# Row maxima of an attention's first group computed inside the projection stage

## Chip, cores and metric

One core of one Trainium2 chip runs the whole program. The metric is the device time of one execution in microseconds; the time of a kernel is the median of its runs. The engines are TensorE (PE), VectorE (DVE), ScalarE (ACT), GpSimd (POOL) and SyncE (SP), which issues most DMAs.

## What is computed

Two layers over x of 4 x 1024 tokens and 128 features, in float32. Each is an attention block with 16 heads of 8 features, then a mixture of 8 experts of which each token uses 2:

```python
x = x + _L0_attn_a_ref(_layernorm(x, axis=-1), ...)     # q, k, v, o with LoRA
x = x + _L0_ffn_ref(_layernorm(x, axis=-1), ...)
x = x + _L0_attn_b_ref(_layernorm(x, axis=-1), ...)     # k and v from a GELU latent, with biases
x = x + _L0_ffn_ref(_layernorm(x, axis=-1), ...)
# inside an attention, for each sequence and head:
scores = jnp.where(causal, jnp.einsum('bhqd,bhkd->bhqk', q, k) / jnp.sqrt(HEAD_DIM), -jnp.inf)
ctx = jnp.einsum('bhqk,bhkd->bhqd', jax.nn.softmax(scores, axis=-1), v)
```

## The kernel before

The program is one sequence of stages, each a block of hand-ordered instruction lists, one per engine, that meet only at semaphores: `project` and `attention` of layer a ("pa", "aa"), closing, routing, experts, and the same for layer b ("pb", "ab"). A block starts when every engine has finished the one before.

**`project`** walks over 8 chunks of 512 tokens. DVE normalizes (`begin`, `finish`, two and one chunks ahead), PE transposes (`turn`, L267) and ACT copies the result to xnT (`copy`, L272). PE then makes q (n = 2c) and k (n = 2c + 1), L407, and v (L413); in layer b also a latent through GELU (L395, L431) from which k (L404) and v come. Each of q and k is cut into three bfloat16 parts: ACT writes the first (L440, L442), DVE the remainder, called "rest" (L480), ACT the second (L449), POOL the third (L507). SP stores the parts to DRAM as rows of 8 products, ten DMAs for a chunk (L530). There are four part buffers, so ACT's first part of chunk c waits until the stores of chunk c - 2 have landed. Before chunk 4's stores, SP issues the 16 loads that bring the parts of group 0 (four heads of one sequence) back to SBUF as qL, kL, qS, kS (`load_group`, L347). At the end SP waits for all stores. PSUM's eight banks are used as two each for transposes, q/k, v and latents.

**`attention`** works on 16 groups. The exact row maximum of the scores is found ahead of the exponentials: PE fills banks of scores with the large products ("maxima", 18 steps of 2 banks, L803 to L834, in a ring of 3 banks) and DVE reduces each bank (L942) into `ways`, then joins them (L949). Steps 0 to 4 belong to the first half of the queries (across, below twice, diagonal twice), 5 to 17 to the second (past 8 times, across, below twice, diagonal twice). POOL cuts the maxima into three parts (`cut_max`, L706 to L712), PE turns them into rows (`turn_max`, L848), ACT copies (L756), and SP sends them into rows of qS (L637). Scores (L859, L863) then already have the maximum subtracted; ACT takes the exponential (L772), POOL masks the diagonal (L736), PE multiplies by v (L881). The maxima of group g + 1 are made within the loop body of group g, in the order that `BODY` writes out; those of group 0 are made in a stretch of their own ahead of the loop. SP's list in attention begins with the two loads of group 1, then the first send, then the weights that later stages need (`later`, L648, among them w1 and w2 of 2 MB each, in layer a only), then per group the second send, stores and loads. PE waits for the first send ahead of unit 0 and for the second ahead of unit 4.

Of the kernel before, what the change touches and what calls it, by code (L numbers as in the profile page):

```python
# [5 lines left out]
ALU = mybir.AluOpType  # L6
ACT = mybir.ActivationFunctionType
AX = mybir.AxisListType
F32 = mybir.dt.float32
# [172 lines left out]
class Norm:  # L182
# [3 lines left out]
    def __init__(self, nc, ctx, tag, x, xn, xnT, ident, one_and_half):  # L186
# [9 lines left out]
        self.bank = [ctx.enter_context(nc.psum_tensor(f"{tag}_xT{i}", [P, CH], F32)) for i in range(2)]  # L196
# [64 lines left out]
    def turn(self, pe, c):  # L261
        nc = self.nc
        self.wait_xn(pe, c + 1)
        if c >= 2:
            pe.wait_ge(self.copied, c - 1)
        for i in range(4):
            last = nc.tensor.transpose(self.bank[c % 2][:, i * P:(i + 1) * P], self.xn[:, 4 * c + i, :], self.ident[:])  # L267
        last.then_inc(self.turned, 1)

    def copy(self, act, c):  # L270
        act.wait_ge(self.turned, c + 1)
        self.nc.scalar.activation(self.xnT[:, c * CH:(c + 1) * CH], self.bank[c % 2][:], ACT.Copy).then_inc(self.copied, 1)  # L272
# [77 lines left out]

def project(nc, tag, x, xn, xnT, ident, one_and_half, x_in, results, v_sb, k, loaded, wq, wk,
            wv, bq, bk, bv, latent, spent):
# [6 lines left out]
    with ExitStack() as ctx:  # L359
# [3 lines left out]
        qk_bank, v_bank, l_bank = ps("qk"), ps("v"), ps("l")  # L363
# [3 lines left out]
        norm = Norm(nc, ctx, tag, x, xn, xnT, ident, one_and_half)  # L367
# [4 lines left out]
        l_ready, l_done = sem("l_ready"), sem("l_done")  # L372
        spent += norm.sems + (adder.sems if adder else [])
        spent += [qk_ready, first_done, rest_done, second_done, third_done, *stored[0], *stored[1],
                  v_ready, v_copied, l_ready, l_done]
# [11 lines left out]
        def _(pe):  # L387
            norm.turn(pe, 0)
            for c in range(N):
                pe.wait_ge(norm.copied, c + 1)  # L390
                src = xnT[:, c * CH:(c + 1) * CH]
                if latent:
                    if c >= 2:
                        pe.wait_ge(l_done, c - 1)
                    nc.tensor.matmul(l_bank[c % 2][0:64, :], latent["wkd"][:], src, start=True,  # L395
                                     stop=True).then_inc(l_ready, 1)
# [14 lines left out]
                for k in range(4):  # L411
                    left = gl[c % 2][:, k * P:(k + 1) * P] if latent else xnT[:, c * CH + k * P:c * CH + (k + 1) * P]
                    last = nc.tensor.matmul(v_bank[c % 2][:, k * P:(k + 1) * P], left, wv, start=True, stop=True)  # L413
                last.then_inc(v_ready, 1)
                if c + 1 < N:
                    norm.turn(pe, c + 1)

        @block.scalar
        def _(act):
# [4 lines left out]
            for c in range(N):  # L424
                if adder and c + 3 < N:
                    adder.scale(act, c + 3)
                if latent:
                    act.wait_ge(l_ready, c + 1)
                    if c >= 2:
                        act.wait_ge(v_ready, c - 1)  # L430
                    nc.scalar.activation(gl[c % 2][:], l_bank[c % 2][0:64, :], ACT.Gelu,  # L431
                                         bias=latent["bkd"][:, 0:1]).then_inc(l_done, 1)
# [22 lines left out]
        def _(dve):  # L455
# [9 lines left out]

            begin(0)
            begin(1)
            norm.finish(dve, 0)
            for c in range(N):
                if c + 2 < N:  # L470
                    begin(c + 2)
                if c + 1 < N:
                    norm.finish(dve, c + 1)
                for s in range(2):
# [8 lines left out]
                if bv is not None:  # L483
# [4 lines left out]
                                            ALU.add).then_inc(v_copied, 1)  # L488

# [21 lines left out]
        def _(sp):  # L511
            for c in range(adder.buffers if adder else 0):
                adder.load(sp, c)
            for c in range(N):
                if c == 4:
# [72 lines left out]
def attention(nc, tag, v_sb, results, k, loaded, later, later_in, spent):  # L588
# [6 lines left out]
    with ExitStack() as ctx:  # L595
# [5 lines left out]
        ways = [sb(f"ways{i}", [P, ROWG, SLOTS, 4, WAYS], F32) for i in range(2)]  # L601
        mx = [sb(f"mx{i}", [P, ROWG, SLOTS * 4], F32) for i in range(2)]
# [10 lines left out]
        v_set = sem("v_set")  # L613
        ring_ready, ring_free = sem("ring_ready"), sem("ring_free")
        joined, chain, cut_done = sem("joined"), sem("chain"), sem("cut_done")
        ways_set, m_loaded = sem("ways_set"), sem("m_loaded")
# [73 lines left out]
        def _(pool):  # L690

            for s in spent:
                nc.gpsimd.sem_clear(s)
            spent[:] = [v_set, ring_ready, ring_free, joined, chain, cut_done, ways_set, m_loaded, st_ready, st_free,
                        sel_done, pv_done]

# [88 lines left out]
        def _(pe):  # L785
            def maxima(par, step, at, bank):

                what, half, i, s = STEPS[step]
                q, kk, first = qL[par], kL[par], half * CH
                rows = [slice(64 * r, 64 * r + LROWS) for r in range(ROWG)]  # L790
                all64 = [slice(64 * r, 64 * r + 64) for r in range(ROWG)]
                out = [ring[(bank + r) % RING] for r in range(ROWG)]
                tiles = [o[:].rearrange("p (t k) -> p t k", t=4) for o in out]
                mask = [k["mask"][a, :].unsqueeze(1) for a in all64]
# [5 lines left out]
                if what == "past":  # L800
                    for r in range(ROWG):
                        free(r)
                        nc.tensor.matmul(out[r][:], q[rows[r], half, s, i * P:(i + 1) * P], kk[rows[r], s, 0:CH],  # L803
                                         start=True, stop=True).then_inc(ring_ready, 1)
                elif what == "across":
                    for t in range(SLOTS):
                        for r in range(ROWG):
                            if t == 0:
                                free(r)
                            mm = nc.tensor.matmul(out[r][:, 256 * t:256 * (t + 1)], q[rows[r], half, t, 2 * P:3 * P],  # L810
                                                  kk[rows[r], t, first:first + 2 * P], start=True, stop=True)
                            if t == SLOTS - 1:
                                mm.then_inc(ring_ready, 1)
                elif what == "below":
                    for r in range(ROWG):
                        free(r)
                        nc.tensor.matmul(out[r][:, 0:P], q[rows[r], half, s, P:2 * P], kk[rows[r], s, first:first + P],
                                         start=True, stop=True)
                    for r in range(ROWG):
                        nc.tensor.matmul(out[r][:, P:CH], q[rows[r], half, s, 3 * P:4 * P],  # L820
                                         kk[rows[r], s, first:first + 3 * P], start=True,
                                         stop=True).then_inc(ring_ready, 1)
                else:
                    for r in range(ROWG):
                        free(r)
                        nc.tensor.matmul(tiles[r], k["pick"][all64[r], 0, :], mask[r].broadcast_to([64, 4, P]),
                                         start=True, stop=False, skip_group_check=True)
                    for r in range(ROWG):
                        nc.tensor.matmul(tiles[r][:, :, 64:P], k["pick"][all64[r], 1, :],
# [806 lines left out]
```

## Time and profile before

| | us |
|---|---|
| median of 3 runs | 1685.37 (1684.28 to 1686.11) |
| profiled execution, its own time | 1688.23 |
| its span | 1686.5 |
| PE busy | 1383.3 (82%) |
| DVE busy | 1093.1 (65%) |
| ACT busy | 866.6 (51%) |
| POOL busy | 712.1 (42%) |
| mean granted clock of PE | 0.888 |

Spans are read from the start of the profiled execution. Layer a's projection lies at about 15 to 96 us, its attention at 96 to 540; layer b's at about 828 to 925 and 925 to 1370. In a timeline row stand the start, the duration, the engine, line and operation with what it writes and reads, the number of instructions merged, and in brackets how long the engine had been idle and what released it. "SPq" rows are the issuing of DMAs, not their data. The granted clock is given as a share of 2.4 GHz, so 0.50 is 1.2 GHz.

### The profile page before, as it was taken

Reading aid. Unit: us, or ns where it says so; the run is one execution under the profiler, and the core shown is the slowest. Engines: PE = TensorE matmul, PEld = TensorE weight load, DVE = VectorE, ACT = ScalarE, POOL = GpSimd, SP = SyncE. Lnnn points to the kernel's source line nnn. Section 1 sums busy time; section 2 is a strip of 40 time slices with the busy share of each in tenths; the row PEclk is TensorE's granted clock in tenths of the full one; section 3 lists DMA queues with packets and bytes.
Section 4 is the critical chain, followed back from the end, with each engine's and each line's share of the span. In section 5 each row is a group of like instructions: output and inputs, shape, how many; then the busy total and the mean of one; then the engine's idle time right before and its main releaser. Section 6 shows DMA issues by size and latency. Waiting matters only on the chain. (4 is left out here: it accounts for less than half of the span.)

```text
span 1686.5 us, 40321 instructions
## 1 busy us (share of the span) xinstructions
PE 1383.3 (82%) x12204; PEld 760.6 (45%) x12205; DVE 1093.1 (65%) x2447; ACT 866.6 (51%) x1382; POOL 712.1 (42%) x1373
## 2 busy tenths in 40 slices
PE   4459999999997659889475899999999956598982
PEld 2213433334332538777332343433433335387771
DVE  6468898888883862222373888888888736622223
ACT  2307777777776013333243377777777730233333
POOL 6502322223222627777564122322322236377774
PEclk9859999999999659999776699999999985599996
DMA  4952222222214201111368122221212141011116
GB/s 133 312 198 78 78 62 68 69 65 64 72 58 105 65 17 48 50 52 50 85 229 289 33 72 68 62 75 57 73 62 68 48 126 49 10 51 51 50 50 163
DMA packets 146064, 143.87 MB, mean 85 GB/s; under 512 B 21136, under 2 KB 130896, under 8 KB 145744
## 3 DMA queue, kind: packets, MB, share of 16 engines
q1 hardware_dynamic: 135952, 123.89, 23.9%
q0 software_dynamic: 9216, 18.89, 4.0%
q8 instruction: 29, 0.48, 0.1%
q10 hardware_dynamic: 832, 0.33, 0.1%
q14 instruction: 35, 0.29, 0.1%
HBM read 71.47 MB, written 70.78 MB: 84 GB/s over the span
## 5 line engine op out<-in xcount | busy, mean ns | idle before, releaser
L942 DVE TENSOR_REDUCE aa_ways<-aa_ring 128x1 f32<-128x512 f32 (+2 forms) x576 | 363.0, 685 | 46.2 <-PE aa_ring L803 20.8
L942 DVE TENSOR_REDUCE ab_ways<-ab_ring 128x1 f32<-128x512 f32 (+2 forms) x576 | 363.0, 685 | 46.1 <-PE ab_ring L803 20.8
L772 ACT ACTIVATE aa_prob<-aa_st 128x1024 f32<-128x1024 f32 (+3 forms) x384 | 294.8, 808 | 85.8 <-PE aa_st L863 82.2
L772 ACT ACTIVATE ab_prob<-ab_st 128x1024 f32<-128x1024 f32 (+3 forms) x384 | 294.8, 808 | 84.6 <-PE ab_st L863 81.0
L736 POOL TENSOR_SCALAR_AFFINE_SELECT aa_prob<-aa_prob 128x512 f32<-128x512 f32 x128 | 81.2, 634 | 293.5 <-ACT aa_prob L772 293.5
L736 POOL TENSOR_SCALAR_AFFINE_SELECT ab_prob<-ab_prob 128x512 f32<-128x512 f32 x128 | 81.2, 634 | 293.3 <-ACT ab_prob L772 293.3
L881 PE MATMUL ab_pv<-ab_prob,v 128*32 128x512 f32 (+3 forms) x1536 | 157.1, 497 | 1.4 <-POOL ab_prob L736 0.9
L881 PE MATMUL aa_pv<-aa_prob,v 128*32 128x512 f32 (+3 forms) x1536 | 157.0, 497 | 1.4 <-POOL aa_prob L736 0.9
L859 PE MATMUL ab_st<-qL,kL 48*128 48x512 bf16 (+3 forms) x768 | 135.1, 330 | 6.0 <-ACT ab_mrow L756 4.1
L859 PE MATMUL aa_st<-qL,kL 48*128 48x512 bf16 (+3 forms) x768 | 135.0, 330 | 6.0 <-ACT aa_mrow L756 4.1
L863 PE MATMUL ab_st<-qS,kS 48*128 48x512 bf16 (+3 forms) x768 | 133.5, 326 | 0.0
L863 PE MATMUL aa_st<-qS,kS 48*128 48x512 bf16 (+3 forms) x768 | 133.4, 326 | 0.0
L1355 DVE TENSOR_SCALAR eb_w1e<-w 128x512 f32 x72 | 31.6, 439 | 112.2 <-PE eb_h L1315 106.9
L1355 DVE TENSOR_SCALAR ea_w1e<-w 128x512 f32 x72 | 30.9, 429 | 111.3 <-PE ea_h L1315 109.5
L1370 ACT ACTIVATE ea_hs<-ea_h 128x512 f32<-128x512 f32 x72 | 43.0, 597 | 96.4 <-PE ea_h L1315 96.4
L1370 ACT ACTIVATE eb_hs<-eb_h 128x512 f32<-128x512 f32 x72 | 43.0, 597 | 95.9 <-PE eb_h L1315 95.9
L1284 POOL DMA_INDIRECT ea_xg<-xn_rows,take x72 | 72.7, 1009 | 30.5 <-issue 21.6
L1284 POOL DMA_INDIRECT eb_xg<-xn_rows,take x72 | 72.2, 1002 | 30.5 <-issue 21.6
L1324 PE MATMUL ea_y<-w,ea_hs 128*128 x576 | 82.7, 287 | 0.0
L1315 PE MATMUL ea_h<-ea_xT,ea_w1e 128*128 128x128 f32 x576 | 82.6, 287 | 0.0
L1315 PE MATMUL eb_h<-eb_xT,eb_w1e 128*128 128x128 f32 x576 | 82.6, 287 | 0.0
L1324 PE MATMUL eb_y<-w,eb_hs 128*128 x576 | 82.2, 286 | 0.0
(323 smaller groups left out, 2485.9 us busy)
## 6 DMA issues: line engine op xcount, KB each, us to landing
qL<-qL_parts SPq DMA_DIRECT2D x128, 96.0 KB
kL<-kL_parts SPq DMA_DIRECT2D x128, 96.0 KB
attention_rows<-aa_oT SPq DMA_DIRECT2D x32, 256.0 KB, 2.0
attention_rows<-ab_oT SPq DMA_DIRECT2D x32, 256.0 KB, 2.0
qS<-qS_parts SPq DMA_DIRECT2D x128, 48.0 KB
kS<-kS_parts SPq DMA_DIRECT2D x128, 48.0 KB
w<-in_w SPq DMA_DIRECT2D x2, 2048.0 KB, 11.9
xnT<-attention_rows SPq DMA_DIRECT2D x8, 512.0 KB, 6.6
```

What stands on the lines that cost most here:

```text
L736: nc.gpsimd.affine_select(out=diag, in_=diag, compare_op=ALU.is_ge, fill=fill, base=0, pattern=[[0, HG], [1, P]], channel_multiplier=-1).t ...
L772: nc.scalar.activation(prob[u % PBUF][:, ROWG * x:ROWG * (x + 1), 0:n], st[bank][:, :, 0:n], ACT.Exp, scale=SCALE).then_inc(st_free, 1)
L859: nc.tensor.matmul(st[bank][:, r, 0:n], kL[par][rows, s, keys], qL[par][rows, c, s, queries], start=True, stop=False, skip_group_check=True)
L863: last = nc.tensor.matmul(st[bank][:, r, 0:n], kS[par][rows, s, keys], qS[par][rows, c, s, queries], start=False, stop=True, skip_group_ch ...
L881: made = nc.tensor.matmul(pv[VW * h:VW * (h + 1), off:off + n], v[par][:, j, h, :], prob[w % PBUF][:, h, 0:n], start=(j == 0), stop=True, ...
L942: nc.vector.tensor_reduce(dst, src, AX.X, ALU.max).then_inc(ring_free, 1)
L1284: pool.indirect_dma_start(xg[t % UNROLL][:], None, xn_dram, bass.IndirectOffsetOnAxis(take[:, t:t + 1], 0)).then_inc(gathered[t % UNROLL], 16)
L1315: last = nc.tensor.matmul(h_bank[r % 2][:, f * P:(f + 1) * P], w1e[r % 2][:, f * P:(f + 1) * P], xT[r % 2][:], start=True, stop=True)
L1324: last = nc.tensor.matmul(y_bank[r % 2][:, 0:D], hs[r % 2][:, f, :], w2[:, bass.ds(e, 1), f, :], start=(f == 0), stop=(f == FC - 1))
L1355: nc.vector.tensor_scalar(w1e[r % 2][:], w1[:, bass.ds(e, 1), :].rearrange("p e f -> p (e f)"), 1.0, None, ALU.mult).then_inc(w1_ready, 1)
L1370: nc.scalar.activation(hs[r % 2][:].rearrange("p f s -> p (f s)"), h_bank[r % 2][:], ACT.Gelu).then_inc(h_ready, 1)
```

## The change

- The code that fills banks with the large products and reduces them goes into a class `Maxima`, with `ways` and `mx` allocated once for both layers and `ways` set to -3e38 in the set-up block.
- `project` fills and takes group 0's 18 steps itself, in two banks ("ring"), one for each r. The map `maxima_at` says which steps follow which chunk: layer a has steps 0 to 7 with chunk 6, 8 to 11 with chunk 7, 12 to 17 at the end; layer b has 0 to 3, 4 to 7 and 8 to 17. PE fills after the chunk's v and ahead of the next `turn`; DVE takes after `finish(c + 1)` and ahead of the chunk's two "rest" operations. DVE ends the stage by waiting for both joins.
- To free two banks, transposes and latents in `project` use one bank each.
- Group 0's load is issued ahead of chunk 3's stores in layer a (`load_at` 3) and stays ahead of chunk 4's in layer b (4).
- `attention` begins with cut, turn, copy and send of the finished maxima; POOL clears the spent semaphores behind that.

```diff
-        qk_bank, v_bank, l_bank = ps("qk"), ps("v"), ps("l")
+        qk_bank, v_bank, ring = ps("qk"), ps("v"), ps("ring")
+        l_bank = ctx.enter_context(nc.psum_tensor(f"{tag}_l", [P, CH], F32)) if latent else None
...
+            def fill(step):
+
+                def free(r):
+                    if step >= 1:
+                        pe.wait_ge(ring_free, ROWG * (step - 1) + r + 1)
+
+                for half, first in ((0, 0), (1, LOW_STEPS)):
+                    if step == first:
+                        pe.wait_ge(loaded[half][0], NL)
+                maxima.fill(k, 0, step, ring, free, ring_ready)
...
                 last.then_inc(v_ready, 1)
+                for step in maxima_at.get(c, ()):
+                    fill(step)
                 if c + 1 < N:
                     norm.turn(pe, c + 1)
+            for step in maxima_at[N]:
+                fill(step)
...
+            def take(c):
+                for step in maxima_at.get(c, ()):
+                    for r in range(ROWG):
+                        dve.wait_ge(ring_ready, ROWG * step + r + 1)
+                        maxima.take(step, r, ring[r], ring_free)
+                    for half, end in ((0, LOW_STEPS), (1, len(STEPS))):
+                        if step + 1 == end:
+                            dve.wait_ge(ring_free, ROWG * end)
+                            maxima.join(half, joined)
...
                 if c + 1 < N:
                     norm.finish(dve, c + 1)
+                take(c)
                 for s in range(2):
...
+            take(N)
+            dve.wait_ge(joined, 2)
...
-                if c == 4:
+                if c == load_at:
...
-            for s in spent:
-                nc.gpsimd.sem_clear(s)
...
-                pool.wait_ge(joined, n + 1)
+                if not (isinstance(n, int) and n < 2):
+                    pool.wait_ge(joined, n - 1)
...
-            nc.gpsimd.memset(zero[:], 0.0)
+            nc.gpsimd.memset(zero[:], 0.0).then_inc(zero_set, 1)
+            pool.wait_ge(zero_set, 1)
+            cut_max(0, 0)
             values(0, 0)
-            pool.wait_ge(v_set, 1)
-            cut_max(0, 0)
+            for s in spent:
+                nc.gpsimd.sem_clear(s)
...
-            pe.wait_ge(lo_loaded[0], NL)
-            pe.wait_ge(hi_loaded[0], NL)
-            for step in range(len(STEPS)):
-                maxima(0, step, ROWG * step, ROWG * step % RING)
-                if step == LOW_STEPS + 3:
-                    turn_max(0, 0, 0, 0)
+            turn_max(0, 0, 0, 0)
...
-            for half in range(2):
-                nc.vector.memset(ways[half][:], -3e38).then_inc(ways_set, 1)
-            dve.wait_ge(ways_set, 2)
-            for n in range(BANKS):
-                row_max(n, n, n % RING)
-                if n == LOW_BANKS - 1:
-                    join_max(0, LOW_BANKS)
-            join_max(1, BANKS)
...
-                    wA["q"][:], wA["k"][:], wA["v"][:], None, None, None, None, spent)
+                    wA["q"][:], wA["k"][:], wA["v"][:], None, None, None, None, spent, 3,
+                    {6: range(0, 8), 7: range(8, 12), 8: range(12, 18)})
...
+                    4, {6: range(0, 4), 7: range(4, 8), 8: range(8, 18)})
```

## Rows read from the trace of the kernel before

**Rows 1.** Stretch, length, busy PE, PEld, DVE, ACT, POOL; PE clock, DMA share, GB/s.

```profile
32.00:96.00 64.00, 26.83 (x105) 16.17 (x103) 26.96 (x77) 21.71 (x41) 33.26 (x81) 0.80 0.93 314
96.40:120.70 24.30, 19.46 (x85) 6.23 (x86) 21.58 (x37) 0.27 (x1) 1.32 (x6) 0.50 0.33 86
148.00:173.00 25.00, 24.41 (x270) 9.56 (x270) 22.66 (x38) 19.02 (x28) 7.11 (x17) 1.00 0.23 70
```

**Rows 2.** Timeline of SyncE's DMA issues, layer a, load to attention.

```profile
59.68 0.35 SPq L347 DMA_DIRECT2D qL<-qL_parts  x1
...
66.68 1.61 SPq L530 DMA_DIRECT2D qL_parts<-pa_parts  x3
...
80.25 2.17 SPq L530 DMA_DIRECT2D qL_parts<-pa_parts  x3
...
92.85 1.22 SPq L530 DMA_DIRECT2D kS_parts<-pa_parts  x2
96.45 0.34 SPq L347 DMA_DIRECT2D qL<-qL_parts  x1
```

**Rows 3.** Timelines of ACT, PE and POOL, layer a, chunks 5 and 6.

```profile
62.32 0.60 ACT L440 ACTIVATE pa_parts<-pa_qk 128x512 bf16<-128x512 f32 x1 [3.65 <-DMA kS_parts<-pa_parts]
72.11 0.60 ACT L440 ACTIVATE pa_parts<-pa_qk 128x512 bf16<-128x512 f32 x1 [7.18 <-DMA qS_parts<-pa_parts]
...
63.46 2.08 PE L407 MATMUL pa_qk<-xnT,wA_q 128*128 128x512 f32 x2 [3.07 <-ACT xnT L272]
66.94 1.05 PE L413 MATMUL pa_v<-wA_v,xnT 128*128 128x128 f32 x8
...
77.45 2.27 POOL L507 TENSOR_TENSOR pa_parts<-pa_rest,pa_parts 128x512 bf16<-128x512 f32 x2 [10.40 <-ACT pa_parts L449]
```

**Rows 4.** Groups by line and shape, 96 to 121.5 us.

```profile
L942 DVE TENSOR_REDUCE aa_ways<-aa_ring 128x1 f32<-128x512 f32 x16 | 9.7, 681 | 0.0
L803 PE MATMUL aa_ring<-kL,qL 48*128 48x512 bf16 x16 | 9.4, 606 | 1.0 <-DVE aa_ways L942 1.0
L820 PE MATMUL aa_ring<-kL,qL 48*128 48x384 bf16 x8 | 2.4, 511 | 0.0
L810 PE MATMUL aa_ring<-kL,qL 48*128 48x256 bf16 x8 | 1.6, 398 | 15.3 <-PEq L359 15.1 <-DVE aa_ways L942 0.2
```

**Rows 5.** Timeline of the start of attention, layer a.

```profile
102.59 0.60 PE L826 MATMUL aa_ring<-mask,pick 64*128 64x512 bf16 x1 [0.69 <-DVE aa_ways L942]
103.32 0.63 SPq L347 DMA_DIRECT2D kS<-kS_parts  x1
103.78 1.29 DVE L942 TENSOR_REDUCE aa_ways<-aa_ring 128x4 f32<-128x512 f32 x2 [0.64 <-PE aa_ring L834]
...
109.57 1.70 SPq L637 DMA_DIRECT2D qS<-aa_mrow  x2
...
116.81 0.91 SPq L648 DMA_DIRECT2D w<-in_w  x2
...
120.72 0.62 PE L859 MATMUL aa_st<-qL,kL 48*128 48x512 bf16 x1
...
132.61 0.38 PE L859 MATMUL aa_st<-qL,kL 48*128 48x512 bf16 x2
```

**Rows 6.** Timelines of PE, POOL and SyncE, layer b, chunks 6 and 7.

```profile
904.53 1.05 PE L413 MATMUL pb_v<-b_wku,pb_gl 64*128 64x128 f32 x8
906.86 1.07 PE L395 MATMUL pb_l<-xnT,b_wkd 128*64 128x512 f32 x2 [0.69 <-ACT xnT L272]
...
907.41 2.26 POOL L507 TENSOR_TENSOR pb_parts<-pb_rest,pb_parts 128x512 bf16<-128x512 f32 x2 [3.75 <-ACT pb_parts L449]
...
908.67 2.37 SPq L530 DMA_DIRECT2D qL_parts<-pb_parts  x3
...
925.78 0.34 SPq L347 DMA_DIRECT2D qL<-qL_parts  x1
```

**Rows 7.** DMA issues on the page: KB each, median us to landing.

```profile
w<-in_w SPq DMA_DIRECT2D x2, 2048.0 KB, 11.9
```

More of the change, by code:

```diff
@@ L195, in __init__ @@
         self.w = sb("w", [P, 4])
-        self.bank = [ctx.enter_context(nc.psum_tensor(f"{tag}_xT{i}", [P, CH], F32)) for i in range(2)]
+        self.bank = [ctx.enter_context(nc.psum_tensor(f"{tag}_xT{i}", [P, CH], F32)) for i in range(banks)]
         self.steps, self.rooted, self.xn_ready, self.xn_pool = (sem("norm_steps"), sem("rooted"), sem("xn_ready"),
@@ L410, in _ @@
                     pe.wait_ge(v_copied, c - 1)
-                for k in range(4):
-                    left = gl[c % 2][:, k * P:(k + 1) * P] if latent else xnT[:, c * CH + k * P:c * CH + (k + 1) * P]
-                    last = nc.tensor.matmul(v_bank[c % 2][:, k * P:(k + 1) * P], left, wv, start=True, stop=True)
+                for t in range(4):
+                    left = gl[c % 2][:, t * P:(t + 1) * P] if latent else xnT[:, c * CH + t * P:c * CH + (t + 1) * P]
+                    last = nc.tensor.matmul(v_bank[c % 2][:, t * P:(t + 1) * P], left, wv, start=True, stop=True)
                 last.then_inc(v_ready, 1)
+                for step in maxima_at.get(c, ()):
+                    fill(step)
                 if c + 1 < N:
                     norm.turn(pe, c + 1)
+            for step in maxima_at[N]:
+                fill(step)
         @block.scalar
@@ L600, in attention @@
         prob = [sb(f"prob{i}", [P, HG, CH], F32) for i in range(PBUF)]
-        ways = [sb(f"ways{i}", [P, ROWG, SLOTS, 4, WAYS], F32) for i in range(2)]
-        mx = [sb(f"mx{i}", [P, ROWG, SLOTS * 4], F32) for i in range(2)]
+        maxima, mx = k["maxima"], k["maxima"].mx
         cut = [sb(f"cut{i}", [P, ROWG, PARTS, SLOTS * 4], BF16) for i in range(2)]
@@ L785, in _, with fill @@
         def _(pe):
[L786 to L794, printed above, removed]
+            def fill(par, step, at, bank):
                 def free(r):
@@ L798, in free @@
                         pe.wait_ge(ring_free, at + r - RING + 1)
[L800 to L829, printed above, removed]
-                                         mask[r][:, :, 0:64].broadcast_to([64, 4, 64]),
-                                         start=False, stop=False, skip_group_check=True)
-                    for b, t in enumerate(POSITIONS):
-                        for r in range(ROWG):
-                            mm = nc.tensor.matmul(tiles[r][:, b, :], q[rows[r], half, s, t * P:(t + 1) * P],
-                                                  kk[rows[r], s, first + t * P:first + (t + 1) * P],
-                                                  start=False, stop=True, skip_group_check=True)
-                            if b == len(POSITIONS) - 1:
-                                mm.then_inc(ring_ready, 1)
@@ L840, in st_wait @@
+                maxima.fill(k, par, step, [ring[(bank + r) % RING] for r in range(ROWG)], free, ring_ready)
             def st_wait(at):
@@ L1474, in hybrid_block @@
         v = [sb(f"v{i}", [P, QB, HG, VW]) for i in range(2)]
+        maxima = Maxima(nc, [sb(f"ways{i}", [P, ROWG, SLOTS, 4, WAYS]) for i in range(2)],
+                        [sb(f"mx{i}", [P, ROWG, SLOTS * 4]) for i in range(2)])
         xn_dram = nc.dram_tensor("xn_rows", (NT, D), F32).ap()
```

143 lines of the change are left out of this document (100 added, 43 removed).

## The prediction

> **What bounds the kernel now.** I first read the page: TensorE (PE) is busy 82% of the span, but that is a mean over stages, so I cut layer a into three stretches [rows 1]. In the projection (32 to 96 us) the DMA engines are 93% busy at 314 GB/s, and PE and VectorE (DVE) are under half. From 96.4 to 120.7 DVE is busy 21.6 of 24.3 us and DMA a third: this is the serial start of attention, 36 banks of row maxima for group 0. In the steady loop (148 to 173) PE is busy 24.4 of 25 us. The change takes work out of the second stretch and puts it into the first, so what counts is what sets the order of time in the first.
>
> The DMA queue's own timeline shows it [rows 2]. SyncE issues one chunk's ten stores in (80.25 - 66.68) / 2 = 6.8 us, the load of group 0 takes 59.68 to 66.68 = 7.0 us, and from the load to the last store's issue at 92.85 + 1.22 = 94.07 the queue has no gap over 0.1 us. Attention starts at 96.45, 2.4 us later, when the last store has landed. So the bound is the stream of stores. The engines run just ahead of it: chunk 6's first stored part is ready at 77.45 + 1.13 = 78.6 (half of the pair in the row) and its stores go out at 80.25, 1.6 us of slack [rows 2, 3]. In layer b there is none: 907.41 + 1.13 = 908.54 against 908.67 [rows 6].
>
> **What the change does to the order.** In a chunk DVE now runs take(c) before the two L480 subtractions ("rest") from which the stored parts are cut, and PE runs fill(c) before turn(c+1). VectorE waits in order: while it waits for a bank, both rests, ScalarE's second parts, GpSimd's third parts, and SyncE's stores wait behind it. Anything over the 1.6 us (or 0.1) of slack leaves the store stream idle.
>
> **The cost of one step with two banks.** Before, the same steps ran on three banks. Now each bank must be reduced before it is refilled. The matmul that writes 512 columns takes 0.606 us at the clock of that stretch (0.50 of full), a reduction 0.681 [rows 4, 1]; a released bank is reloaded some 0.05 later and the next reduction starts some 0.08 after the matmul's end (both estimates: in [rows 5] PE's mask starts within such a gap). A "past" step: 0.68 + 0.05 + 0.61 + 0.08 = 1.42 us. A "diagonal" step: the second bank comes free 0.61 after the first; from its mask to the first reduction 103.78 - 102.59 = 1.19 [rows 5]; so 0.61 + 0.05 + 1.19 + 0.68 = 2.53. "Below", with a last matmul of 0.51, 1.93; "across", with 0.40, 1.82. At full clock the same terms with matmuls shorter by 0.2 to 0.5 us give 1.25 (DVE's own pitch), 2.05, 1.75 and 1.70. The projection runs at 0.80 on the mean, so I keep both ends.
>
> **Layer a.** The load goes in front of chunk 3's stores, so these end 7.0 us later. ScalarE's first part of chunk 5's k waits for them (62.32, released by the landing of kS_parts), and xnT's copy for chunk 6, for which PE waits at 63.46, stands behind it. PE's chunk 6 thus starts 7.0 later, at 70.5, and its value product ends at 66.94 + 1.05 + 7.0 = 75.0 [rows 3]. By itself this is free, as chunk 6 is held anyway until 72.11. Then fills 0 to 7: across, two below, two diagonal, three past. First reduction after 0.7, then 0.7 + 1.9 + 1.9 + 2.5 + 2.5, join 0.9, three past 4.3: 15.2 us at half clock, 13.5 at full. DVE is free at 88.5 to 90.2; the rests, turn(7)'s copy and the second parts, which queue behind each other on ScalarE, bring the third part (0.6, 0.6 and 1.13 us for ScalarE's two copies and POOL's, 0.7 for a rest) to 91.2 to 93.1. Chunk 6's stores start then, not at 80.25: 11 to 13 us of idle stream. PE's chunk 7 (3.0 to 5.5 us: in [rows 3] it took 4.5, 63.46 to 67.99, partly at either clock) ends at 92.4 to 96.9; four past steps end at 98.0 to 103.1; the rests end at 99.3 to 104.5; chunk 7's stores start at 100.7 to 106.1 and would let attention start 6.9 + 2.4 = 9.3 us later, 110.0 to 115.4. Meanwhile DVE takes steps 12 to 17 in 10.8 to 12.3 us: 110.1 to 116.8. DVE ends last. Attention starts 0.6 later: 110.7 to 117.4 instead of 96.45, so **+14.2 to +21.0**.
>
> Attention's start was 120.72 - 96.45 = 24.3 us. What is late next, without the maxima, is group 0's first row of maxima, which scores need: SyncE issues group 1's two loads first (to 103.95, 7.5 us) and then the two sends (1.70 us), and landing takes some 2.3 (an estimate from the 2.4 of the last store). 11.5 us, so 24.3 - 11.5 = **12.8 gained** per layer [rows 2, 5]. Cutting the maxima on GpSimd, the turn and ScalarE's copy hide behind the loads. Layer a: +1.4 to +8.2, middle +4.8.
>
> The weights that come "later" follow the first send on SyncE. Before, they followed it at 111.27, the two 2 MB ones at 116.81, 3.9 us ahead of the first scores, and land 11.9 after issue [rows 5, 7]; now they are issued some 3.2 us behind the first scores. The second send stands behind them, and unit 4 of the group waits for it, whose scores came 132.61 - 120.72 = 11.9 us after the first. If it waits for the weights' data, it lands at 3.2 + 11.9 + 0.5 = 15.6: 3.7 us of stall. If it passes them, 0. I take 3.5, since one queue carries both. Of queued transfers the Trainium skill (DMA: Bandwidth & Descriptors, "Queues, rings and completion order") says that descriptors on one engine's ring are consumed in ring order; by it the cost would be 3.7, and no row of before shows a small transfer behind a large one. Layer a in sum +8.3, from +1.4 to +12.
>
> **Layer b.** The load stays before chunk 4. The value product of chunk 6 ends at 904.53 + 1.05 = 905.6 [rows 6]. Steps 0 to 3: 7.4 to 8.4 us, free at 913.0 to 914.0; with the same queue the third part comes at 915.6 to 916.2 and not 908.5. Chunk 7 on PE, with the latent product and GELU in its middle (from 906.86 three pairs of products at 1.07 and the value product at 1.05, some 4 us at full clock, twice as much at half), ends at 917.8 to 922. Steps 4 to 7: 6.3 to 7.2; rests and the bias addition to 926 to 931. Steps 8 to 17: five past, across, two below, two diagonal, join: 16.4 to 18.7 us, 942.4 to 949.7. Chunk 7's stores have landed before that, at 936 to 940. Attention starts at 943.0 to 950.3 instead of 925.78: +17.2 to +24.5, less 12.8 = **+4.4 to +11.7**, middle +8.
>
> **What costs nothing.** One bank for transposes: turn(c+1) comes behind PE's wait for the copy of chunk c, so the bank is free. One for latents: PE has already waited for GELU of c - 1 to make k. The memsets move to set-up, under the transfers of x. Clearing semaphores on GpSimd now stands behind the first cut, under the loads. The steady loop is the same code.
>
> **The sum.** +8.3 + 8 = +16 us. On the profiled execution's own span of 1686.5 (time 1688.23) that is 1702.5; on the median of 1685.37 it is 1701.4; I say 1702. A measurement of this kernel can tell some 0.2% (3.4 us) from no change.
>
> **Rivals.**
> - The clock stays at full through the fills and the second send passes the weights: +1.4 + 4.4 = +6, 1691. For it: the projection's mean clock is 0.80 with PE busy 42%; against it: in the start of attention PE was busy 80% and its clock 0.50 throughout [rows 1]. Chance 0.22.
> - **Faster**: the takes don't hold the stores. It would need chunk 6's takes to end before chunk 6's rests are due (77 us in layer a, 907 in b), so that only the shorter start is left: -2 x 12.8 + 3.5 = -22, 1663. It decides at a stretch of 12.8 us a projection: below it the change gains. My shortest working gives 14.2 and 17.2, so some 3 us a layer must be wrong the same way. For it: DVE is 42% busy in the projection, there is room; against it: the order in the queue, and 1.6 us of slack. A version of it that lands between, 1675, is as likely. Chance 0.11 for both.
> - **No change**: stretches of about 12.8 to 14. 0.09.
> - The change doesn't do what it says, since the operands are not there when the fills want them: layer a's load is issued by 66.68 - 6.9 = 59.8 and lands some 2.4 later, fills at 75 [rows 2]; layer b's load, unmoved, stands ahead of four chunks' stores of the queue. Chance 0.02, and it would be slower still, by the wait.
> - The forecast, 1695 to 1710: 0.56.
>
> The range takes in all the slower cases and some of no change: 1687 to 1710. Faster 0.11, same 0.09, slower 0.80.
>
> **What would show it.** Gaps of some 10 us in SyncE's queue ahead of chunk 6's stores and 3 us or more ahead of chunk 7's; VectorE's last reduction, not a store, at the end of both projections; first scores 11 to 12 us behind the start of attention; PE idle at unit 4 of layer a's group 0 and not of b's. Wrong: chunk 6's stores at 80 us, or loops that run at another pace after the first group.

## The result, and the profile of the changed kernel

| | before | changed |
|---|---|---|
| median of five runs, us | 1685.37 (1683.12 to 1691.27) | 1701.28 (1700.72 to 1704.52) |
| profiled execution, us | 1688.23 | 1700.72 |
| its span | 1686.5 | 1698.9 |
| PE busy | 1383.3 | 1390.2 |
| DVE busy | 1093.1 | 1092.6 |

The ratio of the runs is 1.0101, with a 95% interval of 1.0085 to 1.0117, and the two medians differ by 15.9 us (a ratio of 1.0094, inside that interval): some 16 us slower. The layers' two stretches from projection to the end of attention (layer b's counted from the issue of group 0's load) account for 13.0 us of the difference of the two spans, 12.4. The rest differs by -0.6 us, which is the sum of -3.9 between the two stretches and +3.3 behind layer b's.

Stretches of layer a in the changed kernel, with the columns of [rows 1]:

```profile
32.00:112.80 80.80, 49.23 (x188) 23.10 (x186) 51.04 (x118) 21.34 (x40) 32.68 (x81) 0.68 0.77 249
73.00:88.00 15.00, 9.78 (x50) 3.81 (x49) 10.87 (x18) 0.64 (x2) 0.00 (x0) 0.70 0.57 189
112.80:122.80 10.00, 0.32 (x3) 0.14 (x5) 0.00 (x0) 0.27 (x1) 2.20 (x10) 0.50 0.46 120
134.00:140.00 6.00, 0.42 (x6) 0.10 (x2) 1.29 (x2) 0.00 (x0) 1.15 (x5) 0.74 0.92 387
```

The projection is 16 us longer and its DMA share fell from 0.93 to 0.77. The start of attention is 10 us of near idleness where it was 24 us of work. The last row is new: 6 us in which PE does almost nothing and the DMA engines are 92% busy.

SyncE's queue, layer a, against [rows 2, 5] (L645 stores, L348 loads, L751 the sends, L762 the weights):

```profile
73.11 1.90 SPq L645 DMA_DIRECT2D qL_parts<-pa_parts  x3
...
78.67 1.21 SPq L645 DMA_DIRECT2D kS_parts<-pa_parts  x2
90.33 1.57 SPq L645 DMA_DIRECT2D qL_parts<-pa_parts  x3
...
101.54 1.56 SPq L645 DMA_DIRECT2D qL_parts<-pa_parts  x3
...
106.58 1.22 SPq L645 DMA_DIRECT2D kS_parts<-pa_parts  x2
112.84 0.34 SPq L348 DMA_DIRECT2D qL<-qL_parts  x1
...
119.81 1.70 SPq L751 DMA_DIRECT2D qS<-aa_mrow  x2
...
127.05 0.92 SPq L762 DMA_DIRECT2D w<-in_w  x2
128.01 1.51 SPq L751 DMA_DIRECT2D qS<-aa_mrow  x2
```

Chunk 6's stores leave at 90.33, 10.4 us after the ones before them (78.67 + 1.21 = 79.88); chunk 7's at 101.54, after 4.9 us more. The last store is out at 107.8, yet attention starts at 112.84. VectorE shows why:

```profile
73.79 1.29 DVE L424 TENSOR_REDUCE ways<-pa_ring 128x2 f32<-128x512 f32 x2 [2.88 <-PE pa_ring L379]
...
83.54 4.06 DVE L424 TENSOR_REDUCE ways<-pa_ring 128x1 f32<-128x512 f32 x6
87.52 1.28 DVE L593 SCALAR_TENSOR_TENSOR pa_rest<-pa_qk,pa_parts 128x512 f32<-128x512 f32 x2
93.76 5.26 DVE L424 TENSOR_REDUCE ways<-pa_ring 128x1 f32<-128x512 f32 x8 [4.96 <-PE pa_ring L372]
98.94 1.28 DVE L593 SCALAR_TENSOR_TENSOR pa_rest<-pa_qk,pa_parts 128x512 f32<-128x512 f32 x2
100.13 1.28 DVE L424 TENSOR_REDUCE ways<-pa_ring 128x1 f32<-128x512 f32 x2
...
103.79 1.29 DVE L424 TENSOR_REDUCE ways<-pa_ring 128x4 f32<-128x512 f32 x2 [0.59 <-PE pa_ring L389]
105.67 1.29 DVE L424 TENSOR_REDUCE ways<-pa_ring 128x4 f32<-128x512 f32 x2 [0.60 <-PE pa_ring L389]
108.20 1.29 DVE L424 TENSOR_REDUCE ways<-pa_ring 128x4 f32<-128x512 f32 x2 [1.24 <-PE pa_ring L403]
110.74 1.29 DVE L424 TENSOR_REDUCE ways<-pa_ring 128x4 f32<-128x512 f32 x2 [1.24 <-PE pa_ring L403]
112.06 0.25 DVE L430 TENSOR_REDUCE mx<-ways 128x16 f32<-128x96 f32 x1
```

The rests of chunk 6 (87.52) stand behind eight steps; the join at 112.06 is the stage's last instruction. "Below" repeats every 1.88 us and "diagonal" every 2.54; of these VectorE waits 0.60 and 1.24 for PE to refill the bank (the brackets).

PE, its two waits in group 0 of layer a:

```profile
122.78 0.61 PE L928 MATMUL aa_st<-qL,kL 48*128 48x512 bf16 x2 [8.23 <-DMA qS<-aa_mrow]
140.19 0.61 PE L928 MATMUL aa_st<-qL,kL 48*128 48x512 bf16 x2 [5.76 <-DMA qS<-aa_mrow]
```

First scores come 122.78 - 112.84 = 9.9 us behind the start of attention (before, 24.3); unit 4 waits 5.76 us for the second send, which stands behind the two weights. In the kernel before, that send also followed them in the queue, 8.3 us behind the end of their issue, and PE came to unit 4 at 132.61 [rows 5] without a wait:

```profile
125.97 1.51 SPq L637 DMA_DIRECT2D qS<-aa_mrow  x2
```

Layer b: SyncE, then VectorE's last join, then PE:

```profile
893.34 0.43 SPq L348 DMA_DIRECT2D qL<-qL_parts  x1
...
912.94 1.23 SPq L645 DMA_DIRECT2D kS_parts<-pb_parts  x2
920.88 1.57 SPq L645 DMA_DIRECT2D qL_parts<-pb_parts  x3
...
932.90 1.57 SPq L645 DMA_DIRECT2D qL_parts<-pb_parts  x3
...
949.66 0.25 DVE L430 TENSOR_REDUCE mx<-ways 128x16 f32<-128x96 f32 x1
...
960.30 0.61 PE L928 MATMUL ab_st<-qL,kL 48*128 48x512 bf16 x2 [8.14 <-DMA qS<-ab_mrow]
```

The same picture with no second stall. Attention started at 950.43; the layer's load of group 0 was issued 5.26 us later than before (893.34 against 888.08). From that issue on, the stage grew by 950.43 - 925.78 - 5.26 = 19.4 us and first scores moved by 5.0. Counted from the layer's first load of all (832.59 against 824.79), the start of attention moved by 16.9 and first scores by 2.5. The part in between, from the layer's first load to group 0's, took 60.75 us instead of 63.29. In its third ten microseconds the granted clock was 0.95 (852.8 to 862.8) and before 0.50 (845 to 855). The only edit there is the single banks, and with these alone ("One bank each", below) it took 64.5; why the clock rose earlier is not shown.

### The profile page after: what moved, and what is told of

Read it like the earlier page. It is cut to its first block and busy times, and to the rows that moved or that the text cites. A ratio compares the mean times of both kernels' runs of the same rounds, so it can differ in the third digit from the quotient of the medians.

```text
span 1698.9 us, 40338 instructions
## 1 busy us (share of the span) xinstructions
PE 1390.2 (82%) x12204; PEld 764.7 (45%) x12205; DVE 1092.6 (64%) x2445; ACT 867.1 (51%) x1382; POOL 711.9 (42%) x1373
## 5 line engine op out<-in xcount | busy, mean ns | idle before, releaser
L424 DVE TENSOR_REDUCE ways<-aa_ring 128x2 f32<-128x512 f32 (+2 forms) x540 | 340.4, 685 | 62.9 <-PE aa_ring L372 28.4
L424 DVE TENSOR_REDUCE ways<-ab_ring 128x2 f32<-128x512 f32 (+2 forms) x540 | 340.3, 684 | 54.5 <-PE ab_ring L372 20.4
```

The source lines that it names most:

```text
L424: self.nc.vector.tensor_reduce(dst, src, AX.X, ALU.max).then_inc(free, 1)
```

## Experiments on the places where the time goes

All are edits of the changed kernel unless it is said otherwise. Ratios are to the kernel before, run on the same chip; the changed kernel has 1.0101.

**The weights behind the second send.**

```diff
-            for dst, src in later:
-                sp.dma_start(dst, src).then_inc(later_in, 16)
...
                 send(par, 1)
+                if first:
+                    for dst, src in later:
+                        sp.dma_start(dst, src).then_inc(later_in, 16)
```

> The changed kernel, but in layer a the weights for later stages are issued behind the second send of group 0, not ahead of it. Theory A (the second send queues behind the 4 MB of weights, and PE's 5.76 us stall at unit 4 of group 0 is that wait): the stall goes to 0, attention a's first group is 5 to 6 us shorter, and the time falls by 5 to 6 us from 1701, to 1695 or 1696. Rival (the send was late for its own sake, through the turn or the copy on ScalarE): the stall stays and so does the time, 1701.

1697.19 us, 1.0062 (1.0046 to 1.0079). The stall at unit 4 is gone, as expected, but only 3.5 of the 5 to 6 us came back: a stall of 2.26 us comes in its place at the start of group 1:

```profile
123.71 0.61 PE L928 MATMUL aa_st<-qL,kL 48*128 48x512 bf16 x2 [8.65 <-DMA qS<-aa_mrow]
154.47 0.61 PE L928 MATMUL aa_st<-qL,kL 48*128 48x512 bf16 x2 [2.26 <-DMA kS<-kS_parts]
```

There PE waits for the lower half of group 2's load, now the transfer behind the weights. 5.76 - 2.26 = 3.5 us; the time from the start of attention to the last copy of oT (ScalarE's copy of the attention's output) is 3.4 us shorter (431.05 against 434.41).

**All steps at the end of the stage.** Both layers' maps become one entry.

```diff
-{6: range(0, 8), 7: range(8, 12), 8: range(12, 18)}
+{8: range(0, 18)}
```

> The changed kernel with all 18 steps of both layers behind the last chunk, none between chunks. Theory B (the projection now ends with VectorE's chain of fills and takes on two banks, 33 us at half clock, and the stores end earlier): chunk 6's and 7's stores of layer a go out without a gap from 79 us on, but attention a starts at 83 + 33.5 = 116.5 to 117.5 instead of 112.8, and b at 951 to 953 instead of 950.4; time 1705 to 1709. Rival (the idle store stream, 11.7 and 4.9 us in layer a, is what made the projection longer, so that filling it gives it back): attention a starts near 100, b near 935, time 1675.

1706.37 us, 1.0117 (1.01 to 1.0134). In layer a the store stream has no gap any more, and the kernel is no faster:

```profile
79.40 2.22 SPq L645 DMA_DIRECT2D qL_parts<-pa_parts  x3
...
86.28 2.17 SPq L645 DMA_DIRECT2D qL_parts<-pa_parts  x3
...
92.09 1.11 SPq L645 DMA_DIRECT2D kS_parts<-pa_parts  x2
...
114.84 0.25 DVE L430 TENSOR_REDUCE mx<-ways 128x16 f32<-128x96 f32 x1
```

Last store out at 93.2, 0.9 us earlier than in the kernel before; VectorE's last join is at 114.84 and attention starts at 115.62, later than in the changed kernel by 2.8. In layer b it starts 61.5 us behind the issue of group 0's load (896.62 to 958.07), where the changed kernel took 57.1 (893.34 to 950.43). It was expected at 951 to 953; part of the miss is that the load too was 3.3 us later. From 93 to 115.6 PE's clock was 0.50. So the 15 us of idle stream are not by themselves what the change costs: with the stores on time, the chain of 36 banks through a ring of two ends the stage by itself.

**The rests ahead of the takes.** PE's `turn(c + 1)` goes ahead of the fills, VectorE's `take(c)` behind the two rests and the bias addition.

```diff
-                take(c)
                 for s in range(2):
...
                                             ALU.add).then_inc(v_copied, 1)
+                take(c)
             take(N)
```

> The changed kernel with the same map of steps, but VectorE does the two rests (and the bias addition) of a chunk before its takes, and PE the next chunk's transposes before its fills. Chunk 6's stores are then on time (79 us in layer a, no gap). Theory B (VectorE's chain ends the projection, not the stores): the takes of chunk 6 start 3 us later, chunk 7 on PE waits behind the fills all the same, attention a starts at 112.5 to 114 and b at 949 to 951, time 1700 to 1703. Rival (the 10 us gap ahead of chunk 6's stores is the loss): attention a starts 8 to 10 us sooner and so does b, time near 1684.

1698.6 us, 1.0073 (1.0046 to 1.01), an interval that overlaps the changed kernel's, so no clear gain. Chunk 6's stores leave at 79.59, on time; chunk 7's at 95.74; the last join is at 111.40 and attention starts at 112.18, 0.66 earlier than in the changed kernel. The stream was mended by 5.8 us at chunk 7 and next to nothing of it reached the end of the stage. In layer b the stretch from group 0's load to attention even grew, from 57.1 to 58.6 us.

**Group 1's loads in the projection.** They leave attention's list and are issued ahead of chunk 6's stores.

```diff
-            load(1, 1, 0)
-            load(1, 1, 1)
...
+                if c == 6:
+                    for half in range(2):
+                        load_group(nc, sp, k, loaded, 1, 1, half)
```

> The changed kernel, with group 1's two loads issued in the projection ahead of chunk 6's stores, where SyncE now idles for 11 us (a) and 7 us (b), and no longer ahead of the first send. Theory C (the first scores wait 9.9 us for two loads to be issued, then the send): first scores come 5 us after the start of attention instead of 9.9 and 9.9, 4.7 us less for each layer, and the projections end as before since the loads fill idle time; time 1691 to 1693. Rival (loads in the gap delay the stores and with them chunk 7, or the scores wait for something else): 1698 to 1702.

1693.21 us, 1.0036 (1.0022 to 1.005). First scores wait 3.31 us instead of 8.23:

```profile
119.74 0.61 PE L929 MATMUL aa_st<-qL,kL 48*128 48x512 bf16 x2 [3.31 <-DMA qS<-aa_mrow]
```

The send is issued at 116.76 and done at 118.46, so it lands 1.3 us later. The last join came 1.9 us later (113.94), where the projection had been expected to end as before; net, first scores are 3.0 earlier in layer a and, counted from group 0's load, 1.8 earlier in b (65.1 us against 67.0), not 4.7 in each.

**One bank each and the load at chunk 3, on the kernel before.** No fills, no takes.

```diff
-        if c >= 2:
-            pe.wait_ge(self.copied, c - 1)
+        if c >= banks:
+            pe.wait_ge(self.copied, c - banks + 1)
...
-                if c == 4:
+                if c == (4 if latent else 3):
```

> The kernel before with three parts of the change alone: one bank each for the projection's transposes and latents, and layer a's load of group 0 ahead of chunk 3's stores. The maxima stay where they were. Theory (they cost nothing: PE has already waited for what the second bank would hide, and the load takes the same 7 us of the stream): stores end at 94 us, attention a starts within 1 us of 96.45, b's projection keeps its length, time within 0.2% of before. Rival (single banks or the earlier load lengthen the projections, and part of the change's loss is theirs): attention a or b starts 2 us or more later.

1687.64 us, 1.0 (0.9985 to 1.0015). Chunk 6's stores at 79.55, attention at 95.81 and 925.29, against 80.25, 96.45 and 925.78. These parts of the change cost nothing that the runs can tell.

**Four banks behind the last chunk.** Its two q/k banks are free once the rests are taken.

```diff
+        banks = [*ring, *qk_bank]
...
+                    if slot(n) >= 2:
+                        pe.wait_ge(rest_done, 2 * N)
```

> The changed kernel, but the steps behind the last chunk (6 in layer a, 10 in b) rotate over four banks, the two of the ring and the two of q and k, which are free by then. Theory (with two banks a reduction waits for the refill of its own bank: 1.39 us a past step, 2.53 a diagonal one at half clock, against 1.3 for two reductions back to back): a's tail falls from 12.2 to about 8.8 us, b's from 17.8 to about 13.8, attention starts 3 to 4 us sooner in each, time 1693 to 1695. Rival (PE at half clock can't fill faster than that anyway): less than 1 us in each, 1700.

1696.57 us, 1.0061 (1.0043 to 1.008). The tail runs at VectorE's own pace:

```profile
102.62 1.28 DVE L424 TENSOR_REDUCE ways<-pa_ring 128x4 f32<-128x512 f32 x2
103.81 1.28 DVE L424 TENSOR_REDUCE ways<-pa_qk 128x4 f32<-128x512 f32 x2
...
107.66 0.25 DVE L430 TENSOR_REDUCE mx<-ways 128x16 f32<-128x96 f32 x1
```

1.20 us a step for every kind; six steps take 7.4 us (100.22 to 107.62) where they took 11.9 (100.13 to 112.03). The join moved 4.4 us, the start of attention only 1.0 (111.81) and not the 3 to 4 expected: now the last store, out at 108.58, ends last. In layer b, whose tail is longer than its stores, chunk 6's stores to attention shrank from 29.6 to 27.1 us.

**Layer a's steps from chunk 5 on.**

```diff
-{6: range(0, 8), 7: range(8, 12), 8: range(12, 18)}
+{5: range(0, 4), 6: range(4, 6), 7: range(6, 8), 8: range(8, 18)}
```

> The changed kernel with layer a's steps moved one chunk up: 0 to 3 with chunk 5, where PE and VectorE wait some 9 and 6 us for stores, 4 and 5 with chunk 6, 6 and 7 with chunk 7, 8 to 17 at the end. Layer b as it is. Theory B (the length of VectorE's chain from the first fill on sets the end, so work put into its waits comes off): operands land near 62, chunk 6's stores start at 80, chunk 7's near 88, attention a starts at 106 to 107.5 instead of 112.8, time 1694 to 1696. Rival (each step put ahead of rests delays the stores by as much): 112 to 113, 1701.

1695.88 us, 1.0062 (1.0039 to 1.0084). Chunk 6's stores leave at 80.67, chunk 7's at 89.85, the last join is at 105.94 and attention starts at 106.72, 6.1 earlier.

```profile
80.67 1.57 SPq L645 DMA_DIRECT2D qL_parts<-pa_parts  x3
...
89.85 1.57 SPq L645 DMA_DIRECT2D qL_parts<-pa_parts  x3
...
105.94 0.25 DVE L430 TENSOR_REDUCE mx<-ways 128x16 f32<-128x96 f32 x1
```

VectorE's idle time ahead of chunk 6 is where steps fit at little cost to the stores: the gaps ahead of chunks 6 and 7 are 1.9 and 2.9 us instead of 10.4 and 4.9.

**Together.** Four edits: weights behind the second send, group 1's loads issued in the projection but behind all its stores, the early map in layer a, and four banks behind the last chunk. Layer b gets `{8: range(0, 18)}`, which with two banks had cost it 4.4 us; with four it was not tried by itself.

> All that the runs point to: layer a's steps as in the run before this, layer b's all behind the last chunk, four banks there, group 1's loads issued at the end of the projection, the later weights behind the second send. Theory: attention a starts at 101 to 103 and its first scores come 5.2 us after (107.5, before 120.7), no stall at unit 4; in layer b the stretch falls from 24.65 to about 12 us behind the chunk that is due (attention starts 12 to 13 us later than in the kernel before, counted from the load of group 0, first scores 6 us sooner). Sum -12 and -6 against before: 1667 to 1670. Rival (the two kernels' loss is not additive in these parts, something else is late): 1680 or more.

1669.79 us, 0.99 (0.988 to 0.992). Against the kernel before, first scores are at 107.58 instead of 120.72 in layer a; in b they come 55.2 us behind group 0's load (877.88 to 933.03) instead of 62.0 (888.08 to 950.05). Apart from the 3.3 us ahead of the first scores, one wait for data is left in layer a:

```profile
139.60 0.61 PE L941 MATMUL aa_st<-qL,kL 48*128 48x512 bf16 x2 [3.92 <-DMA kS<-kS_parts]
```

It is group 2's lower load, issued 127.63 to 131.5 behind weights issued at 119.26. Layer b, which has no weights to load, has no such wait.

**The weights behind group 2's second load.**

They move from behind the second send of group 0 to here:

```diff
                 load(g + 2, par, 1)
+                if first:
+                    for dst, src in later:
+                        sp.dma_start(dst, src).then_inc(later_in, 16)
```

> As e_best, except that the later weights are issued behind group 2's second load (which e_best ended issuing at 139.2 us) and no longer behind group 0's second send. e_best had a new wait of 3.92 us at 139.60 in layer a, released by the landing of kS; its two 2 MB weights were issued at 119.26, and the DMA engines were fully busy from 124 to 136. Theory A, the loads that group 1 and 2 need wait behind the weights on the same queue: the 3.92 us wait is gone or under 0.5 us, and the program is some 3 us shorter than e_best, about 1667, unless the weights now stall the sends of group 1 (then PE waits on a qS row some 6 us long near 155 to 160 us, and it is 1670 again). Theory B, the wait is group 2's load itself, which is issued only once group 0's scores are done while PE reaches group 1 earlier than before: the wait stays 3 to 4 us and the time 1670. Layer b, which has no weights, is the control: no such wait there by A; by B the same wait in b's group 1.

1683.97 us, 0.9979 (0.9963 to 0.9995). The wait on kS is gone, and the expectation's "unless" came true at twice its size: group 1's second send, issued at 146.34 right behind the weights (144.41 + 1.67), kept PE waiting 12.90 us.

```profile
158.36 0.61 PE L941 MATMUL aa_st<-qL,kL 48*128 48x512 bf16 x2 [12.90 <-DMA qS<-aa_mrow]
```

**The weights on ScalarE's queue.** In the changed kernel, and then in the combined one. SyncE's list keeps the other weights (`later[:-2]`).

```diff
                             copy_max(2 * (g + y) + x, x, base + at, bank)
+                            if first and x == 1:
+                                for dst, src in later[-2:]:
+                                    act.dma_start(dst, src).then_inc(later_in, 16)
```

> The changed kernel with one edit: the two 2 MB weights leave SyncE's list of later loads and are issued by ScalarE, on its own queue, right behind its copy of group 0's second maxima, so at about 128 us in layer a, within a microsecond of SyncE's second send. Theory A, order within one queue: the stall at unit 4 (5.76 us in the changed kernel) is gone, since nothing large stands ahead of the send on SyncE's queue any more; time of the profiled run near 1696, like the kernel with the weights behind the send (1697). Theory B, the transfers share the 16 DMA engines and any 4 MB in flight hold the small send: the stall stays at 4 to 7 us with the same data in flight at the same time, and the time stays at 1701.

1702.22 us, 1.0102 (1.0087 to 1.0118), no different from the changed kernel. ScalarE's queue, SyncE's and PE:

```profile
128.77 0.84 ACTq L893 DMA_DIRECT2D w<-in_w  x2
...
129.06 1.51 SPq L751 DMA_DIRECT2D qS<-aa_mrow  x2
...
142.07 0.61 PE L931 MATMUL aa_st<-qL,kL 48*128 48x512 bf16 x2 [6.24 <-DMA qS<-aa_mrow]
```

The stall stays: 6.24 us with nothing large ahead of the send on its own queue.

> As e_best (1669.8, wait of 3.92 us on kS at 139.60), with the two 2 MB weights issued by ScalarE on its own queue right behind its copy of group 0's second maxima, about 113 us. Theory A, order within one queue: no send, store or load of SyncE waits for them, the 3.92 us wait is gone, no new wait over 1 us appears in groups 0 to 2, and the time is 1665 to 1667. Theory B, sharing of the DMA engines: the loads of group 2 or the second send still wait 3 us or more, time 1669 or more. Group 2's loads are 2.3 MB themselves and issued while the weights are in flight, so a mixed outcome, a wait of 1 to 2 us, would mean that sharing counts too.

1673.41 us, 0.9939 (0.9925 to 0.9953). Again theory B: PE waits 6.47 us for the second send, and the 3.92 us wait on kS is gone. (A group's loads are half of what the expectation says: 4 x (96 + 96 + 48 + 48) KB = 1.15 MB by the sizes on the page.)

```profile
127.40 0.61 PE L944 MATMUL aa_st<-qL,kL 48*128 48x512 bf16 x2 [6.47 <-DMA qS<-aa_mrow]
```

**The weights in the one pause that holds them.** The combined kernel, weights on SyncE's queue behind group 15's first send.

```diff
             step(GROUPS - 2, 0, False, False)
+            for dst, src in later[-2:]:
+                sp.dma_start(dst, src).then_inc(later_in, 16)
```

> As e_best, with the two 2 MB weights still on SyncE's queue but issued in the last pause of layer a's loop that has no loads: behind group 15's first send, which e_best issued at about 494 to 496 us; the next SyncE transfer that anybody waits for is group 15's second send, some 13 us later. After the runs with the weights on ScalarE's queue, whose sends waited as long (6.24 and 6.47 us) as behind them on SyncE's (5.76), the theory is that transfers share the DMA engines, and whatever must land within some 13 us of the weights' issue waits for them, in whatever queue. By it: no wait of over 1 us on a qS or kS row in groups 0 to 14, a wait of 0 to 2 us at unit 4 of group 15, and 1665 to 1668 us against e_best's 1669.8. The rival, that some first use of SyncE's or of the pages of the parts in DRAM makes the early waits whatever the weights do: a wait of 3 to 4 us stays at 139 us and the time stays at 1670.

1666.45 us, 0.9886 (0.9868 to 0.9905): the lowest median of all, though its interval overlaps that of the combined kernel, 0.988 to 0.992. What the trace shows is that the wait of 3.92 us is gone. The weights leave at 488.43, the next send that PE needs at 501.65, and in all of layer a's attention PE waits for data once, ahead of the first scores:

```profile
107.41 0.61 PE L943 MATMUL aa_st<-qL,kL 48*128 48x512 bf16 x2 [3.29 <-DMA qS<-aa_mrow]
```

## Why the prediction was right, and where it was not

- **VectorE's order idles the stores: right.** From the first fill to the last take, chunk 6's steps were reckoned at 13.5 to 15.2 us and took 83.54 + 4.06 - 73.37 = 14.2; the idle stream was put at 11 to 13 us and is 10.4. PE had begun them at 73.37 and not at 75.0, so the stores left at 90.33, before the 91.2 to 93.1 of the working. The clock in that stretch was 0.70, between the two ends that the working kept. The step lengths held: "diagonal" 2.53 reckoned and 2.54 measured, "below" 1.93 and 1.88, "past" 1.25 to 1.42 and 1.35 (4.06 for three).
- **VectorE's join ends both stages: right.** +14.2 to +21.0 and +17.2 to +24.5 were forecast, +16.4 and, from group 0's load on, +19.4 measured (+16.9 from the layer's first load on).
- **The shorter start: undersized.** 12.8 us was reckoned, with 2.3 us for a send to land, taken from the last store, and 7.5 for the issue of group 1's loads. The send landed some 1.3 us after its issue, the loads took 7.0 (112.84 to 119.81), and the gain was 24.3 - 9.9 = 14.4 us per layer. So a longer stage pays up to 14.4 us and not 12.8.
- **The stall at unit 4: right place, undersized.** 3.5 us was taken, 5.76 measured. The weights were issued 4.3 us behind the first scores, not 3.2; their issue took 0.9, the send's arrival 12.2 more, and PE had reached unit 4 after 11.7 (140.19 - 5.76 - 122.78): 4.3 + 0.9 + 12.2 - 11.7 = 5.7.
- **Its reason: wrong.** The working took the stall "since one queue carries both". On a queue of its own the same 4 MB held the send as long (6.24 and 6.47 us). The Trainium skill (DMA: Bandwidth & Descriptors, "Queues, rings and completion order") was cited for descriptors of one ring being consumed in order. The changed kernel's 5.76 us fits that, but it fits the other reading as well, and the two runs with two queues show that sharing one queue isn't needed for the wait. That the cause is the sharing of the DMA engines is argued from these runs, not shown by one of its own. The prediction also said that no row of before shows a small transfer behind a large one; the send at 125.97 is one, but it landed before anyone waited for it, and so gives no price.
- **Layer b: +8 forecast, +3.8 measured.** First scores moved 5.0 (start +19.4, gain 14.4), inside the +4.4 to +11.7 of the working; the rest of the layer gave back 1.2. This counts from group 0's load; from the layer's first load first scores moved by 2.5, below the range, by a clock that rose earlier in chunks that no step of the working speaks of. Layer a: +8.3 forecast, +9.2 measured: first scores +2.1 (122.78 against 120.72), unit 4 +7.6 (140.19 against 132.61, the stall less 0.2), and 1.6 more in the loop behind it. The 1.6 are the clock: from unit 4's first scores to the next pair of 512 columns PE does the same work in both kernels and takes 144.49 - 140.19 = 4.30 us instead of 135.31 - 132.61 = 2.70, busy throughout, at a granted clock of 0.59 (140.2 to 144.5) instead of 1.00 (132.6 to 135.3); the two later rows stand below the list. No term of the prediction had it.
- **The sum:** +16 forecast; the medians differ by 15.9, the two profiled spans by 12.4, since the profiled execution of before lay 2.9 us above its median and that of the changed kernel 0.6 below. That the sum met the medians so closely is luck: layer b was too dear by 4.2, layer a too cheap by 0.9, and within a the first scores were too dear by 2.7 (+4.8 against +2.1) while the stall (3.5 against 5.5 net) and the clock behind it (0 against 1.6) were too cheap by 3.6.
- **The faster rival: half of its condition was wrong.** It wanted the takes no longer to hold the stores, so that only the shorter start is left. With the stores of layer a on time at both chunks (all steps at the end) the ratio was 1.0117. Its other half, a bound on how much a stage may grow, holds at 14.4 us. What has to be short is the distance from the last chunk to the last join; steps made early in VectorE's idle time shorten it (attention 6.1 us earlier), and so do more than two banks (the join 4.4 us earlier). Which of the four combined edits the gain needs was not tried. By themselves they lowered the ratio by 0.0039 (weights), 0.0065 (group 1's loads), 0.0040 (four banks) and 0.0039 (early map); 1.0101 less all four is 0.9918, against 0.99 measured. By this sum, an estimate, the change would come out slightly below 1 with any one of them left out.

The rows where that next pair starts, in the changed kernel and in the one before:

```profile
144.49 0.38 PE L928 MATMUL aa_st<-qL,kL 48*128 48x512 bf16 x2
```

```profile
135.31 0.38 PE L859 MATMUL aa_st<-qL,kL 48*128 48x512 bf16 x2
```

What stays open is why the clock in the first chunks of layer b's projection rose earlier and what in the DMA system holds the send behind the weights.

## What to carry to other kernels

Work moved into the idle time of an engine pays only if the chain that it forms there is no longer than the one it leaves: here both stages were bounded by VectorE and PE handing two banks to and fro. Four banks, an earlier beginning in layer a, and loads and weights placed anew turned +16 us into -19 (1666.45 us against 1685.21 beside it, 0.9886). Before a serial start is shortened, list the transfers that had been hidden under it, large prefetches above all, and place them by what must land within their transfer time, not by their place in a queue. Let a queue's gaps lead to the engine that makes them, but then ask whether the stream or the engine ends the stage.

## What the runs showed of the hardware

- **4 MB just issued hold a small transfer for about 12 us, in the same queue or in another.** The small one is a send of 12 KB, whose issue begins within a microsecond of the end of the weights'. From the end of the weights' issue to PE's release it was 140.19 - 127.97 = 12.2 us (changed kernel), 158.36 - 146.08 = 12.3 (behind group 2's loads), 142.07 - 129.61 = 12.5 and 127.40 - 115.14 = 12.3 (ScalarE's queue). The weights themselves land 9.8 to 12.9 us after issue (here with ScalarE's queue in the changed kernel):

```profile
w<-in_w ACTq DMA_DIRECT2D x2, 2048.0 KB, 11.7
```

- **A send of maxima by itself lands some 1.3 us after its issue ends**, about half of the 2.4 us between the last store's issue and the next stage [rows 2], from which the prediction took it (121.51 to 122.78 in the changed kernel, 118.46 to 119.74 with group 1's loads out of the way).
- **A pair of 512-column banks is reduced every 1.20 us when four banks feed VectorE**, whatever matmuls fill it. With two it is 1.2 to 1.4 us where one matmul fills a bank (6.15 us for five pairs with the rests ahead, 5.26 for four, 11.02 for eight), but 1.88 where it takes two products ("below") and 2.54 where it takes a mask and four ("diagonal"), at a granted clock of 0.50 (100 to 112 us of the changed kernel); with chunk 6, at 0.81 on the mean (73.8 to 82.1), they took 1.72 and 2.28 to 2.53.
